# A recommendation tower: a table half by lookup, half by gather; layer 2 with its operands exchanged; split one-hots; another order of the second stage

## What was changed

Table `LOOKED_UP[0]` is looked up for the first three tiles only (384 columns), and its rows are gathered for the last tile, as a 15th slot there. Its high-part matmuls start one-hot by one-hot. ScalarE makes the first one-hot for tables 1 and 3 to 9 of the list (before: 1, 3, 5, 7, 9). The one-hots of the last two tables are made for the first 256 samples, and for the other 256 behind the last table's low parts. For tiles 0 to 2 layer 2 has `h1` as the weights and `W_top2` as the moving operand, so that samples lie on the partitions; VectorE then adds the bias, and does the Relu and layer 3 in one instruction with a sum. One transpose turns the three columns of results into rows. The last tile keeps the old form. Weights are loaded earlier, and the second stage has another order, its Gram steps now being ranges of groups of four samples.

```diff
+FIRST_TILES = 3
-STORES = ((0, 1), (1, 2), (2, TILES))
+LAST = TILES - 1
+def group(t, g):
+    slots = GROUPS[g]
+    return range(slots[0], NG + 1) if g == TURNS - 1 and t >= FIRST_TILES else slots
+def looked_up(j):
+    return FIRST_TILES * LANES if j == 0 else B
 def work_order():
-    behind = {2: (0, 0), 3: (0, 1), 4: (0, 2), 5: (0, 3), 6: (1, 0), 7: (1, 1), 8: (1, 2)}
+    behind = {2: (0, 0), 3: (0, 1), 5: (0, 2), 6: (0, 3), 7: (1, 0), 8: (1, 1)}
...
+              ("part", NL - 2, 0), ("part", NL - 2, 1), ("part", NL - 1, 0), ("part", NL - 1, 1), ("turn", 1, 2),
+              ("gram", 0, (0, 8)), ("bottom", 0, 0), ("turn", 1, 3), ("turn", 2, 0), ("part", NL - 2, 2),
+              ("gram", 0, (8, 20)), ("part", NL - 2, 3), ("part", NL - 1, 2), ("gram", 0, (20, 32)),
+              ("part", NL - 1, 3), ("turn", 2, 1), ("gram", 1, (0, 4)), ("bottom", 0, 1), ("gram", 1, (4, 12)),
+              ("turn", 2, 2), ("pairs", 0, 0), ("gram", 1, (12, 16)), ("bottom", 1, 0), ("l1", 0, 0), ("turn", 2, 3),
+              ("gram", 1, (16, 32)), ("l1", 0, 1), ("l1", 0, 2), ("l1", 0, 3), ("gram", 2, (0, 12)), ("turn", 3, 0),
+              ("l2", 0, 0), ("pairs", 1, 0), ("gram", 2, (12, 24)), ("l1", 1, 0), ("bottom", 1, 1), ("l1", 1, 1),
+              ("turn", 3, 1), ("gram", 2, (24, 32)), ("l1", 1, 2), ("l1", 1, 3), ("turn", 3, 2), ("l2", 1, 0),
+              ("turn", 3, 3), ("bottom", 2, 0), ("pairs", 2, 0), ("gram", 3, (0, 20)), ("bottom", 2, 1), ("l1", 2, 0),
+              ("l1", 2, 1), ("gram", 3, (20, 32)), ("l1", 2, 2), ("l1", 2, 3), ("l2", 2, 0), ("bottom", 3, 0),
+              ("pairs", 3, 0), ("bottom", 3, 1), ("columns", 0, 0), ("l1", 3, 0), ("l1", 3, 1), ("l1", 3, 2),
+              ("l1", 3, 3), ("l2", 3, 0), ("l2", 3, 1), ("l3", 3, 0)]
 def by_act(j):
-    return LOOKED_UP[j] in LONG or paired(j) and j < NL - 1
+    return 0 < j < NL - 2 and (paired(j) or j >= FIRST)
 @block.sync
-            sp.wait_ge(oh_used, 2 * (NL - 3))
+            sp.wait_ge(oh_used, 2 * (NL - 4))
             sp.dma_start(w1b[:], w1[ZC * ZK:, :]).then_inc(w1b_in, 16)
...
-            sp.wait_ge(part_done, 1)
+            sp.wait_ge(oh_used, 2 * (NL - 3))
             for c in range(1, ZC):
                 sp.dma_start(w1z[:, c, :], w1[c * ZK:(c + 1) * ZK, :]).then_inc(w1z_in, 16)
-            sp.wait_ge(gram_done, 1)
+            sp.wait_ge(oh_used, 2 * (NL - 3) + 1)
             sp.dma_start(w2_sb[:], w2.rearrange("(c k) n -> k c n", c=M1)).then_inc(w2_in, 16)
 @block.vector
+                            of = slice(0, looked_up(t) if t < NL - 2 else PART)
+                            ins = nc.vector.tensor_scalar(onehot[:, n % OH_RING, k, of], far[:, t % FAR_RING, of], float(c),
                                                           None, ALU.is_equal)
...
                         rest(t, half)
+                    if t == NL - 1:
+                        for n in range(2 * (NL - 2), 2 * NL):
+                            j, half = divmod(n, 2)
+                            for k in range(chunks(j) // 2):
+                                c = half * chunks(j) // 2 + k
+                                ins = nc.vector.tensor_scalar(onehot[:, n % OH_RING, k, PART:], far[:, j % FAR_RING, PART:],
+                                                              float(c), None, ALU.is_equal)
+                            ins.then_inc(oh_late, 1)
...
+                elif step == "l2" and t < LAST:
+                    dve.wait_ge(l2_done, t + 1)
+                    nc.vector.tensor_tensor(biased[:], ring[:, bank(step, t), 0:H2], b2_rows[:],
+                                            ALU.add).then_inc(h2_biased, 1)
+                    dve.wait_ge(h2_biased, t + 1)
+                    nc.vector.scalar_tensor_tensor(weighted[:], biased[:], 0.0, w3_rows[:], ALU.max, ALU.mult,
+                                                   accum_out=y[:, t:t + 1]).then_inc(y_ready, 1)
 @block.tensor
-                                nc.tensor.matmul(acc[:, look_bank(t), :], part_of[:, t % HL_RING, c * D:(c + 1) * D],
-                                                 onehot[:, n % OH_RING, k, :],
+                                nc.tensor.matmul(acc[:, look_bank(t), 0:looked_up(t)], part_of[:, t % HL_RING, c * D:(c + 1) * D],
+                                                 onehot[:, n % OH_RING, k, 0:looked_up(t)],
...
+                elif step == "l2" and t < LAST:
+                    for k in range(M1):
+                        pe.wait_ge(h1_ready, M1 * t + k + 1)
+                        mm = nc.tensor.matmul(ring[:, b, 0:H2], h1[:, t % 2, k, :], w2_sb[:, k, :], start=(k == 0),
+                                              stop=(k == M1 - 1))
+                    mm.then_inc(l2_done, 1)
+                elif step == "columns":
+                    pe.wait_ge(y_ready, LAST)
+                    nc.tensor.transpose(ring[0:LAST, b, 0:LANES], y[:], ident[:]).then_inc(y_turned, 1)
```

More of the change, by code:

```diff
@@ L54 @@
 UNITS = U // UNIT
-STEPS = 4
-STEP = U // STEPS
 BANKS = 2
@@ L104, in work_order @@
             order.append(("turn", *behind[j]))
[L107 to L116, removed]
[5 rows of a table removed]
+    order.append(("compare", NL - 1, 0))
+    order += [
+              ("part", NL - 2, 0), ("part", NL - 2, 1), ("part", NL - 1, 0), ("part", NL - 1, 1), ("turn", 1, 2),
[3 more added lines that the diff above has]
+              ("turn", 2, 2), ("pairs", 0, 0), ("gram", 1, (12, 16)), ("bottom", 1, 0), ("l1", 0, 0), ("turn", 2, 3),
[3 rows of a table added]
+              ("turn", 3, 3), ("bottom", 2, 0), ("pairs", 2, 0), ("gram", 3, (0, 20)), ("bottom", 2, 1), ("l1", 2, 0),
[3 rows of a table added]
     return order
 ORDER = work_order()
-USES = [s for s in ORDER if s[0] in ("turn", "pairs", "l2", "l3")]
+USES = [s for s in ORDER if s[0] in ("turn", "pairs", "l2", "columns", "l3")]
 def bank(step, i, part=0):
@@ L174, in turn_count, with tower @@
     return TURNS * t + g + 1
-def tower(nc, bottom, ids, ids_t, ids_16, tables, w1, b1, w2, b2, w3, out):
+def tower(nc, bottom, ids, ids_t, ids_16, tables, w1, b1, w2, b2, b2_row, w3, w3_row, out):
     ctx = ExitStack()
@@ L195, in tower @@
         h1 = sb("h1", [128, 2, M1, LANES])
-        h2 = sb("h2", [128, 2, M2, LANES])
+        h2 = sb("h2", [128, M2, LANES])
+        biased = sb("biased", [128, H2])
+        weighted = sb("weighted", [128, H2])
         z = sb("z", [128, NF * DELTAS])
-        y = sb("y", [1, B])
+        y = sb("y", [128, LAST])
+        y_rows = sb("y_rows", [LAST, LANES])
+        y_last = sb("y_last", [1, LANES])
         ids_sb = sb("ids_sb", [128, TILES * TABLES], I32)
         bot = sb("bot", [128, B])
-        rows = sb("rows", [128, TILES, NG, D])
+        rows = sb("rows", [128, TILES, NG + 1, D])
         emb = sb("emb", [128, TILES, LANES, FP])
@@ L246, in tower @@
         oh_dve = sem("oh_dve")
+        oh_first = sem("oh_first")
         oh_act = sem("oh_act")
+        oh_late = sem("oh_late")
         oh_used = sem("oh_used")
@@ L266, in tower @@
         h2_dve = sem("h2_dve")
+        h2_biased = sem("h2_biased")
+        y_ready = sem("y_ready")
+        y_turned = sem("y_turned")
+        y_copied = sem("y_copied")
         l3_done = sem("l3_done")
-        y_ready = sem("y_ready")
+        y_last_ready = sem("y_last_ready")
         block = ctx.enter_context(nc.Block())
@@ L331, in _ @@
             for t in range(TILES):
-                for g, slots in enumerate(GROUPS):
-                    for slot in slots:
-                        table = GATHERED[slot]
+                for g in range(TURNS):
+                    for slot in group(t, g):
+                        table = (GATHERED + LOOKED_UP)[slot]
                         col = t * TABLES + table
@@ L406, in _ @@
                         act.wait_ge(oh_used, 2 * (t + 1))
-                        nc.scalar.copy(emb[:, :, :, first:first + 2],
-                                       acc[:, b:b + 2, :].rearrange("d j (t p) -> d t p j", t=TILES)
-                                       ).then_inc(emb_look, 2)
+                        tiles = FIRST_TILES if t == 1 else TILES
+                        nc.scalar.copy(emb[:, 0:tiles, :, first:first + 2],
+                                       acc[:, b:b + 2, 0:tiles * LANES].rearrange("d j (t p) -> d t p j", t=tiles)
+                                       ).then_inc(emb_look, 1 if t == 1 else 2)
+                        if t == 1:
+                            nc.scalar.copy(emb[:, tiles:, :, first + 1],
+                                           acc[:, b + 1, tiles * LANES:].rearrange("d (t p) -> d t p", p=LANES)
+                                           ).then_inc(emb_look, 1)
                     if t == NL // 2:
@@ L415, in _ @@
                     samples, half = divmod(part, 2)
-                    if (t, half) == (NL - 1, 1):
+                    if (t, part) == (NL - 2, 1):
+                        act.wait_ge(part_done, 1)
```

(110 more changed lines are left out.)

67 lines of the change are left out of this document (36 added, 31 removed), and 5 rows, old and new, of the table behind.

## The computation

```python
e = jnp.stack([tbl_0[ids[:, 0]], ..., tbl_25[ids[:, 25]]], axis=1)     # 512 x 26 x 128
all_emb = jnp.concatenate([bottom[:, None, :], e], axis=1)             # 512 x 27 x 128
gram = jnp.einsum('bfd,bgd->bfg', all_emb, all_emb)
z = gram[:, TRIU_I, TRIU_J]                                            # 351 pairs of a sample
h = jnp.concatenate([z, bottom], axis=1)
h = jnp.maximum(h @ W_top1 + b_top1, 0.0)                              # 479 -> 512
h = jnp.maximum(h @ W_top2 + b_top2, 0.0)                              # 512 -> 256
y = h @ W_top3                                                         # 256 -> 1
```

## The kernel as it stood

| | us |
|---|---|
| median of 3 runs | 108.0 |
| profiled execution, its own time | 107.05 |
| its span in the profile | 105.2 |
| PE busy | 98.5 |
| DVE busy | 63.6 |
| ACT busy | 56.2 |
| POOL busy | 59.7 |

### Profiler output for the unedited kernel

The page is one execution under the profiler, slowest core; times in us unless marked ns, Lnnn a source line. Parts: engine busy times, 40 slices in busy tenths (PEclk is TensorE's granted clock), DMA queues, the critical chain, the costliest instruction groups (busy, mean ns, idle before and its releaser), DMA issues.

```text
span 105.2 us, 3611 instructions
## 1 busy us (share of the span) xinstructions
PE 98.5 (94%) x1546; PEld 83.9 (80%) x1546; DVE 63.6 (60%) x142; ACT 56.2 (53%) x96; POOL 59.7 (57%) x63
## 2 busy tenths in 40 slices
PE   4999999999999996999979999899899989999993
PEld 4777877888888784888969989699799979997970
DVE  2499999999999999999930029008300920092000
ACT  5548869719939986962732324524163327224331
POOL 2777778877777887777877777777770000000000
DMA  2889899999999999544527652221221000000000
GB/s 51 250 263 244 201 248 253 237 250 222 217 235 225 220 227 224 117 77 124 139 58 231 137 177 56 61 67 51 58 56 31 0 6 0 6 6 0 0 0 0
DMA packets 6221, 13.21 MB, mean 126 GB/s; under 512 B 2027, under 2 KB 2554, under 8 KB 6206
## 3 DMA queue, kind: packets, MB, share of 16 engines
q1 hardware_dynamic: 4246, 9.25, 36.4%
q0 software_dynamic: 1792, 3.67, 14.6%
q10 hardware_dynamic: 168, 0.07, 0.3%
HBM read 12.97 MB, written 0.01 MB: 123 GB/s over the span
## 4 chain that ended last, share of the span: by engine, by line
PE 48%; DVE 40%; issue 8%; ACT 2%; POOL 1%; ACTq 0%; POOLq 0%; DVEq 0%
DVE onehot L507 30%; PE acc L692 12%; PE acc L658 11%; DVE lo L494 10%; PE ring L704 7%; PE acc L623 6%; PE acc L683 4%; PE ring L635 3%; PE ring L714 2%; PE acc L562 2%; PE ring L666 1%; PE acc L576 1%; ACT far L367 1%; ACT h L468 0%; ACT h L457 0%
## 5 line engine op out<-in xcount | busy, mean ns | idle before, releaser
L336 POOL DMA_INDIRECT rows<-tbl,ids_sb x56 | 59.0, 1053 | 18.3 <-issue 16.8
L507 DVE TENSOR_SCALAR onehot<-far 125x512 fp32r<-125x512 f32 x95 | 35.6, 434 | 1.3 <-ACT far L367 1.3
L597 PE MATMUL acc<-onehot,hi 125*128 125x512 f32 x84 | 23.6, 404 | 0.2 <-DVE onehot L507 0.2
L597 PE MATMUL acc<-onehot,lo 125*128 125x512 f32 x84 | 22.4, 390 | 0.0
L517 DVE COPY gram<-acc 128x432 f32<-128x432 f32 x4 | 3.7, 913 | 28.5 <-PE acc L658 28.5
L597 PEld LDWEIGHTS acc<-onehot,lo 125*128 125x128 f32 x84 | 15.8, 188 | 3.5
L353 ACT CAST hi<-raw 125x1024 fp32r<-125x1024 f32 (+1 forms) x11 | 12.0, 1090 | 12.1 <-PE acc L597 6.0
L597 PEld LDWEIGHTS acc<-onehot,hi 125*128 125x128 f32 x84 | 14.9, 188 | 4.2 <-DVE onehot L507 1.6
L494 DVE TENSOR_TENSOR lo<-raw,hi 125x512 fp32r<-125x512 f32 (+1 forms) x24 | 16.8, 700 | 0.0
L658 PE MATMUL acc<-emb 128*27 128x27 f32 x1024 | 12.8, 192 | 1.4 <-issue 1.3
L658 PEld LDWEIGHTS acc<-emb 128*27 128x27 f32 x1024 | 10.8, 104 | 3.9 <-issue 2.6
(11 more groups left out here) (41 smaller groups left out, 76.3 us busy)
## 6 DMA issues: line engine op xcount, KB each, us to landing
raw<-tbl SPq DMA_DIRECT2D x9, 448.0 KB
raw<-tbl SPq DMA_DIRECT2D x2, 560.0 KB
ids_b<-ids SPq DMA_DIRECT2D x4, 256.0 KB, 9.3
rows<-tbl,ids_sb POOLq DMA_INDIRECT x56, 6.8
w1z<-w SPq DMA_DIRECT2D x3, 234.0 KB
w_sb<-w SPq DMA_DIRECT2D x1, 512.0 KB
raw<-tbl SPq DMA_DIRECT2D x9, 52.0 KB
raw<-tbl SPq DMA_DIRECT2D x2, 224.0 KB
```

Of the source, the lines that this page charges most:

```text
L336: nc.gpsimd.indirect_dma_start(out=rows[:, t, slot, :], out_offset=None, in_=tables[table], in_offset=bass.IndirectOffsetOnAxis(ap=ids_sb[ ...
L507: ins = nc.vector.tensor_scalar(onehot[:, n % OH_RING, k, :], far[:, t % FAR_RING, :], float(c), None, ALU.is_equal)
L597: mm = nc.tensor.matmul(acc[:, look_bank(t), :], part_of[:, t % HL_RING, c * D:(c + 1) * D], onehot[:, n % OH_RING, k, :], start=(half == ...
```

## On the chip

Run time went down by 5.0%.

| | before | after |
|---|---|---|
| median | 107.59 us (107.12 to 108.4, 4 runs) | 102.34 us (101.95 to 102.55, 4 runs) |
| ratio | | 0.950, 95% interval 0.9426 to 0.9575 |
| profiled execution, its own time | 107.05 | 102.21 |
| its span | 105.2 | 100.5 |
| PE busy | 98.5 | 95.8 |

The fourth run of before came with the runs of after. The kernel is 5 per cent faster. The span is 4.7 us shorter: 2.45 us of it are won by the turn that follows the first parts (the first 256 samples of the last two looked-up tables), and 2.25 us behind it.

What follows compares the result with a forecast made beforehand. VectorE was taken to set the pace up to about 53 us, then TensorE, busy nearly without a break. First stage 3.2 + second stage 2.3 - gathers 0.6 = 4.9 us gained, so 103.1 us; range 100.8 to 105.6 us.

Steps and rivals of the forecast that it cites:

- What bounds the first stage: First stage, up to about 53 us: VectorE sets the pace, TensorE's own work close behind; 3.2 us gained.
- Three one-hots to ScalarE: First stage: 1.1 us off VectorE, mostly lost, as each costs ScalarE 0.635 + 0.633 us, 3.8 us for three.
- The first table's narrower one-hots: First stage: the first table's eight one-hots are a quarter narrower, up to 0.7 us off VectorE.
- Late halves: First stage: half of each of 16 one-hots made after the first parts; at most 3.0 us off VectorE, estimated 2.2.
- The second stage: Behind the first parts: layer 2 saves 1.2 us, layer 3 1.8 us, transposes and a moved turn cost 0.7; net 2.3.
- The gathers: Second stage's last turn: TensorE, there near 80.5 us, waits 0.5 to 1 us for the 57th gather's rows.
- The landing: Second stage, 57th gather: starts near 79.1 us and lands near 81.5 us.

## Review

### Why the forecast time held though the way to it was partly wrong

The time was forecast at 103.1 us with a range of 100.8 to 105.6, and 102.34 us was measured. The main cause of the gain is this. In the second stage TensorE's stream of matmuls sets the time, and the change made it shorter: 11.1 us of layers 2 and 3 became 8.6. In the first stage two streams ended at the same time, VectorE's one-hots and TensorE's matmuls with a wait of 1.02 us for gathered rows in them, and the change shortened both: half of the last two tables' one-hots are made later, and the turns come a table later. With layers 2 and 3 put back into the old form the profiled execution took 2.7 us more; with the turns of the gathered rows put back to their old places the kernel took 104.82 us, and with the one-hots put back 104.62 us, each against 102.34.

- **What bounds the first stage.** The prediction said that VectorE sets the pace up to about 53 us, with TensorE close behind. The first half held: VectorE waited for nothing from 4.68 to 52.98 us in the old trace, and with only the turns moved in the old kernel TensorE came to the last tables 1.5 us sooner and still began their last pieces at 53.00 us, where it had been 53.03. The second half was priced too low: TensorE had no room of its own either. Four matmuls of 512 columns follow one another every 0.91 us in both traces, 0.2275 each. This is near what the Trainium skill's page "TensorE: Matmul & The Clock Gate" gives in "Wait — 56ns, not 53.3ns?", the column count over 2.4 GHz plus some 2.5 ns, 215.7 ns for 512 columns; the granted clock was 1.00 here, the 2.4 GHz level, and the trace is 5% above the page. So the first stage, forecast 3.2 us shorter, became 2.45 us shorter, and that only as TensorE's wait for rows went too.
- **Three one-hots to ScalarE.** The prediction expected them to be mostly lost, as ScalarE was three quarters busy. They were lost: with them undone the kernel took 102.56 us, a difference inside the noise. The trace bears the reason out in part. With them VectorE was 0.95 us further ahead at 43 us and then stood 0.43 us and 0.53 us for ScalarE; without them it stood for neither. For the first of these waits ScalarE had been busy nearly without a break since 35.84 us (8.39 of 8.46 us); for the second it had itself stood 1.44 us, so that wait is not owed to its load.
- **The first table's narrower one-hots.** Up to 0.7 us was counted. With this undone alone the kernel took 102.71 us, a difference inside the noise, so what it gives stays open. In the new trace the next table's rows had landed and been split only at 9.5 us, and ScalarE's one-hot followed at 10.7 us, so that TensorE started that table's low parts at 11.09 us, after 11.20 us in the old one: the start that was won at 5.67 us instead of 6.26 was mostly waited away.
- **Late halves.** The last two tables' one-hots are made for 256 samples first and for the others later. The size was about right: 0.375 - 0.25 = 0.125 us each, 2.0 us for 16, where 2.2 was estimated. With these late halves the turn behind the matmuls of those first 256 samples came at 51.60 us, and without them at 53.88, 2.28 us later, both with ScalarE making one-hots for five tables and all else as changed: without them TensorE stopped twice there until four one-hots of 512 columns were made.
- **The wait for rows.** The prediction had no term for it at all: the old page shows 1.0 us of TensorE idle for the gathered rows' DMA, and the diff puts every turn from the third on one table later. It is a missing term of the first stage, and a condition for its gain: in the changed kernel with the turns put back, TensorE began the last matmuls of those first 256 samples at 53.70 us, no sooner than the 53.63 us of the old kernel.
- **The two gains do not add.** The last matmuls of those first 256 samples began at 53.63 us in the old kernel, at 53.60 with only the turns late (the whole kernel then took 1.01 times the old time), at 53.70 in the changed kernel with the turns put back, at 53.30 in the changed kernel with VectorE's one-hots put back, and at 51.17 in the changed kernel, which has both. Taken out of the new kernel one at a time, the turns cost 2.5 us and the one-hots 2.3, where the whole first stage gained 2.45.
- **The second stage.** 2.3 us less work was forecast; layers 2 and 3 alone fell by 2.5 us, and the stretch from the end of those first 256 samples' matmuls to the end of the span by 2.25 us (50.99 to 48.74), with one turn more in it. Of these 2.25 us TensorE's busy time is 1.68 (47.46 to 45.78) and its idle time 0.57. Layer 2 was sized too high: 0.4 us a tile was forecast, and by the busy times it was 8.7 / 4 - 5.7 / 3 = 0.28. How much of the idle time the new order of the stage saved is not shown, as no run undid it alone.
- **The gathers.** The prediction took off 0.6 us for a wait at the last turn. The 57th gather did start at 79.08 us, as forecast, but TensorE came to the turn at 82.19 us, not near 80.5, since the new order puts layer 2 of the second tile and one more turn ahead of it, and TensorE waited for nothing there. The landing was forecast well, at 2.4 us: the gathers from 60 us on took 2.5 by their median. This term was mis-sized: it measured zero. Its error of 0.6 us and the first stage's of 0.75 us offset one another, so that the sum came out near is in part luck.

### What to carry to other kernels

Where two engines are both busy all the time, their streams can end a stage together, and shortening one of them brings little or nothing (here even 1% more time); undone one at a time, each costs about the whole of that stage's gain. Try them together. And a recorded wait is not the price of its cause: the one for VectorE's one-hots showed as 0.44 us and grew to 0.77 + 0.66 us as soon as TensorE came sooner. Ask whether the engine waited for had itself stood idle; where it had not, its whole stream is what counts. A transfer that is issued at its own pace, like the gathers here, wants its consumer late enough for its longest landing (up to 9.4 us in the new trace), and not only for that of one trace.

### What the runs showed of the hardware

Gathers landed late: the profile's page gives a median over all of them of 6.8 us from issue to landing before and 8.3 us after, and while the tables were loading the DMA engines had no room (their share was 1.04 in the window from 30 to 40 us after). From 60 us on, behind the loads, the median was 2.7 us before and 2.5 us after. The Trainium skill's page "DMA: Bandwidth & Descriptors" gives in "Anatomy of one DMA — SWDGE (gpsimd) path" about 2.0 us plus the bytes over 436 GB/s, by which a 64 KB gather would take an estimated 2.15 us; the median over all gathers is three to four times that and decides for this kernel, while the gathers from 60 us on come within 0.6 us of the estimate. GpSimd still began one every 1.25 us in the second stage, and that pace was the same in all kernels.

VectorE's one-hot fell from 0.375 to 0.25 us when its columns halved, in groups of four both times, and to 0.225 us with 16 in a row; so by an estimate from these, 0.075 to 0.125 us of it does not shrink with the columns. A float32 matmul of layer 2 shows in the trace as two records (24 for the 12 matmuls of three tiles). One record took 5.7 / 24 = 0.24 us of TensorE with 256 moving columns, against 8.7 / 64 = 0.136 us with 128: exchanging the operands of layer 2 took a tile from 2.18 us to 1.9 us by these busy times.
